# Gated cross-attention with a routed low-rank layer on one core: four in-order queues rearranged, the base weights' pieces spread over five heads

### Which function is being tuned?

```python
h_q = (rmsnorm(layernorm(x), ln_weight) @ w_q.T)       # 32 heads x 128
h_k = key_value_states @ w_k.T
h_v = key_value_states @ w_v.T
score = einsum('bqhd,bkhd->bhqk', h_q, h_k) + position_bias[None]
score = softmax(where(mask, score, -inf)); score = where(mask, score, 0.0)
attn = einsum('bhqk,bkhd->bqhd', score, h_v).reshape(b, lq, H * DH)
x = x + tanh(g_xattn[0]) * (layernorm(x) + attn @ w_out.T)
y = layernorm(x)
x = x + tanh(g_ffn[0]) * (y @ W_base.T + b_base + routed_low_rank_update(y))
```

### What was edited?

Seven edits, no arithmetic among them. (1) The five pieces "last" go with heads 26 to 30, one each, where heads 30 and 31 had two and three. (2) GpSimd makes the rest P6 of a finished pair ahead of scaling head h+2's first half, and P4 and P7 behind it as before. (3) In the groups that prepare output weights ScalarE does the three `wo_hi` behind the four `keep_u2`, not ahead. (4) In the heads ScalarE copies out both turned halves and rounds (or saves) the second attended half of head h at the end of its turn ahead of the second four exps of head h+2; it did that rounding at the start of the next turn, behind those exps. (5) In group 11 VectorE makes two output blocks ahead of one rest of output weights. (6) VectorE adds the first unit of "before" ahead of the row maxima of h+2's first half, and (7) the others of the first two items right behind these maxima, ahead of `sum_p7`, `block_lo` or `attn_rest`; where the items are tiles only (7) applies.

```diff
--- before.py
+++ after.py
@@ -330,8 +330,8 @@
 
 
         pieces_at = {h: [("head", h)] for h in STANDARD}
-        pieces_at[LAST - 1] += [("last", 0), ("last", 1)]
-        pieces_at[LAST] += [("last", 2), ("last", 3), ("last", 4)]
+        for i in range(C + 1):
+            pieces_at[LAST - 1 - C + i] += [("last", i)]
         split = [piece for h in STANDARD for piece in pieces_at[h]]
         piece_of_head = {h: split.index(("head", h)) for h in STANDARD}
 
@@ -775,10 +775,12 @@
                 for n in pieces_of(h):
                     piece_lo(n)
                 ahead = h + 2 < H and h > 0
+                if second:
+                    sum_lo(h - 1, S_P6)
                 if ahead:
                     scale_probs(h + 2, 0)
                 if second:
-                    for i in SUM_STEPS[1:]:
+                    for i in (S_P4, S_P7):
                         sum_lo(h - 1, i)
                 elif summed:
                     sum_lo(h - 1, S_P5)
@@ -964,12 +966,12 @@
                 if g > 1:
                     next_hi(g, S_P2)
                 next_hi(g, S_P5)
-                if g in W_TURNS:
-                    wo_hi(W_TURNS[g], (S_P1, S_P2, S_P5))
                 for t in range(PLACES):
                     keep_u2(g, t)
                 if g == 1:
                     next_hi(g, S_P2)
+                if g in W_TURNS:
+                    wo_hi(W_TURNS[g], (S_P1, S_P2, S_P5))
                 for t in range(PLACES):
                     keep_u3(g, t)
                 next_hi(g, S_P6)
@@ -1086,8 +1088,6 @@
             for h in range(H):
                 summed = h > 0 and by_seven(h - 1)
                 second = summed and of_pair(h - 1)[3]
-                if h > 0:
-                    second_half_rounded(h - 1)
                 if second:
                     sum_hi(h - 1, S_P6)
                 for n in pieces_of(h):
@@ -1102,11 +1102,10 @@
                 first_half_rounded(h)
                 if h + 1 < H:
                     copy_probsT(h + 1, 0)
+                    copy_probsT(h + 1, 1)
+                second_half_rounded(h)
                 if 0 < h and h + 2 < H:
                     exp_scores(h + 2, 1)
-                if h + 1 < H:
-                    copy_probsT(h + 1, 1)
-            second_half_rounded(LAST)
 
             def make_y(t):
                 act.wait_ge(f_pow, 2 * t + 2)
@@ -1534,9 +1533,10 @@
             g = GROUPS - 1
             next_lo(g - 1, S_P4)
             next_lo(g - 1, S_P3)
-            wo_lo(W_TURNS[g - 1], (S_P6, S_P7, S_P4, S_P3))
+            wo_lo(W_TURNS[g - 1], (S_P6, S_P7, S_P4))
             for t in (0, 1):
                 make_c11(g, t)
+            wo_lo(W_TURNS[g - 1], (S_P3,))
             ln_stage(g)
             for t in (0, 1):
                 make_c22(g, t)
@@ -1572,15 +1572,19 @@
                     sum_p5(h - 1)
                 if 1 < h and h + 1 < H:
                     prob_scales(h + 1, 1)
+
+                early = 1 if before and before[0][0] == "unit" else 0
+                for item in before[:early]:
+                    add_out(item)
                 if ahead:
                     negate_and_max(h + 2, 0)
+                for item in before[early:2]:
+                    add_out(item)
                 if second:
                     sum_p7(h - 1)
                     block_lo(h - 1, 1, S_P3)
                 elif h > 0 and not summed:
                     attn_rest(h - 1, 1)
-                for item in before[:2]:
-                    add_out(item)
                 if ahead:
                     prob_scales(h + 2, 0)
                 for item in before[2:]:
```

### What does the profiler show before the change?

One profiled execution on the slowest core, in us unless ns is written; L12 is line 12 of the kernel. 1 busy time (PEld: TensorE's weight loads), 2 busy tenths in 40 slices (PEclk: granted clock), 3 DMA queues, 4 the chain that ended last, 5 costly groups with the idle time before them and its releaser, 6 DMA issues.

```text
span 863.2 us, 13347 instructions
## 1 busy us (share of the span) xinstructions
PE 829.7 (96%) x4310; PEld 695.2 (81%) x4310; DVE 536.3 (62%) x1301; ACT 453.8 (53%) x1098; POOL 443.9 (51%) x321
## 2 busy tenths in 40 slices
PE   9999998999999999999999999899999998999897
PEld 7788787888888888878878887787888887888776
DVE  6976577634433585765643675677667766666574
ACT  4645363545445464635533766556665664545332
POOL 0286528162544536162513766666666666444465
PEclk9999999999999999999999999999999999999999
DMA  6456687856464455869679795877777667532011
GB/s 243 167 190 230 218 303 282 301 208 213 139 221 147 162 161 192 307 258 324 230 288 301 270 320 204 282 241 244 258 247 268 228 233 257 176 112 85 25 38 62
DMA packets 105827, 186.35 MB, mean 216 GB/s; under 512 B 8480, under 2 KB 50592, under 8 KB 105760
## 3 DMA queue, kind: packets, MB, share of 16 engines
q1 hardware_dynamic: 105760, 185.52, 62.0%
HBM read 114.71 MB, written 70.78 MB: 215 GB/s over the span
## 4 chain that ended last, share of the span: by engine, by line
PE 56%; DVE 16%; ACT 9%; POOL 8%; issue 5%; DMA 5%; ACTq 0%; SPq 0%; DVEq 0%; POOLq 0%
PE chain L1682 8%; PE chain L1684 8%; PE chain L1683 8%; PE extra L1682 6%; PE extra L1684 6%; PE extra L1683 6%; POOL forms L770 4%; ACT probs L987 4%; DVE probs L1403 3%; PE chain L1831 2%; PE chain L1866 2%; DMA wo_scr<-t_raw 2%; PE extra L1880 1%; PE extra L1883 1%; PE extra L1886 1%
## 5 line engine op out<-in xcount | busy, mean ns | idle before, releaser
L710 POOL TENSOR_TENSOR w_lo<-w_raw,w_hi 128x1024 fp32r<-128x1024 f32 x33 | 82.0, 2487 | 202.2 <-ACT w_hi L852 202.2
L987 ACT ACTIVATE probs<-probs,neg_max 128x128 f32<-128x128 f32 x256 | 99.5, 390 | 64.6 <-DVE neg_max L1403 64.6
L746 POOL TENSOR_TENSOR probs<-probs,prob_scale 128x512 f32<-128x512 f32 x64 | 66.6, 1040 | 97.7 <-DVE prob_scale L1414 96.2
L1682 PE MATMUL chain<-t_hi,w_hi 128*128 128x512 f32 x256 | 100.1, 391 | 1.3 <-ACT kept_u L884 1.3
L738 POOL TENSOR_TENSOR full_bias<-mask_bias,pos_bias 128x1024 f32<-128x1024 f32 x32 | 76.3, 2385 | 47.0 <-DVE neg_max L1403 28.8
L1684 PE MATMUL chain<-t_hi,w_lo 128*128 128x512 f32 x256 | 99.6, 389 | 0.0
L1683 PE MATMUL chain<-t_lo,w_hi 128*128 128x512 f32 x256 | 99.6, 389 | 0.0
L852 ACT ACTIVATE w_hi<-w_raw 128x1024 fp32r<-128x1024 f32 x59 | 62.4, 1060 | 70.6 <-PE extra L1684 58.9
L1682 PE MATMUL extra<-t_hi,w_hi 128*128 128x512 f32 x192 | 75.0, 390 | 1.0 <-DVE dve_out L1222 1.0
L1866 PEld LDWEIGHTS chain<-probsT,v 128*128 128x128 f32 x512 | 64.7, 191 | 12.5 <-issue 9.7
L1684 PE MATMUL extra<-t_hi,w_lo 128*128 128x512 f32 x192 | 74.7, 389 | 0.0
(11 more groups left out here) (219 smaller groups left out, 2070.7 us busy)
## 6 DMA issues: line engine op xcount, KB each, us to landing
w_ring<-wo_scr SPq DMA_DIRECT2D x35, 512.0 KB, 5.7
kT<-k_scr SPq DMA_DIRECT2D x32, 512.0 KB, 4.2
qT<-q_scr SPq DMA_DIRECT2D x32, 512.0 KB, 5.3
v<-v_scr SPq DMA_DIRECT2D x32, 512.0 KB, 4.4
v_scr<-dve_out SPq DMA_DIRECT2D x48, 256.0 KB, 4.1
k_scr<-dve_out SPq DMA_DIRECT2D x48, 256.0 KB, 2.4
q_scr<-dve_out SPq DMA_DIRECT2D x48, 256.0 KB, 3.5
wo_scr<-t_sum SPq DMA_DIRECT2D x20, 512.0 KB, 3.7
```

Source lines behind the costliest of these rows:

```text
L710: pool.tensor_tensor(w_lo[i][:, :], w_from[i][:, :], w_hi[i][:, :].bitcast(F32), ALU.subtract).then_inc(w_lo_made[i], 1)
L746: pool.tensor_tensor(probs[p][:, a:b, :], probs[p][:, a:b, :], prob_scale[:, p, a:b].unsqueeze(2).broadcast_to([P, HALF, P]), ALU.mult).th ...
L987: ins = act.activation(probs[p][:, b, :], probs[p][:, b, :], ACT.Exp, bias=neg_max[:, p, b:b + 1], scale=-1.0, accum_out=sums[:, p, b:b + 1])
L1682: pe.matmul(to, lh, rh, start=start, stop=False, skip_group_check=True)
```

### How long did it take before?

| | us |
|---|---|
| median of 3 runs (859.49 to 863.91) | 862.3 |
| profiled execution, its own time | 865.01 |
| span of its instructions | 863.2 |
| PE busy | 829.7 (96%) |
| PEld busy | 695.2 (81%) |
| DVE busy | 536.3 (62%) |
| ACT busy | 453.8 (53%) |
| POOL busy | 443.9 (51%) |
| mean granted TensorE clock | 0.996 |

### What happened to the run time?

The edit saved 3.0% of the run time.

The changed kernel takes **836.7 us** (median of 4 runs, 836.35 to 836.98) where the kernel before takes 863.1 (859.49 to 864.13): ratio 0.9701, 95% interval 0.9671 to 0.9731. The forecast was 838. The profiled execution went from 865.0 to 836.98 (span 863.2 to 835.2), -28.0 where the sum said -24.7.

A forecast was written before the change was run, and what follows sets the result against it. The prediction took a loop over the other engines, longer than TensorE's work, as the bound in the pairs. Terms summed to -24.7 us: 840.3 from the profiled 865.0, 837.6 from the median, so forecast 838, range 830 to 851.

The forecast's parts named there:

- The eight pairs, -12.0: Heads 8 to 23: eight pairs gain 1.5 us each, -12.0; bounds 1.7 each (-13.6) and nothing.
- The steps of the loop: From `keep_b12` to the next over ScalarE, VectorE and GpSimd, never TensorE: 20.5 us falls to 18.6, under TensorE's 18.8.
- The step -0.7 for edits 4, 6 and 7: In the pairs' loop: the sum P6 waits for unit adds done at 9.5 us, where it was 10.2.
- Heads 4 to 7, -4.5: Where units are not yet added: P4 waits fall from 3.5 us to 0.5 (-3.0), low clock goes (-1.5).
- Groups, -7.3: First stage: three `keep_u2` waits go, all but 0.2 of 4.8 us; low clock 1.7; group 11's output block 1.0.
- Head 24, -2.2: In head 24 the longest wait for a unit add, 2.3 us, goes: -2.2.
- The end, -2.3: At the end the wait for the last piece's rest, 2.3 us, goes: -2.3.
- Heads 26 to 29, +3.6: Exps behind `attend` make tile adds late for TensorE: about 0.9 us a head, +3.6; bounds 0 and 1.2 each.
- 1, the loop stays ahead: P6's rest may stay in the pairs' loop: TensorE waits 1.1 us more a pair, about 845 us; chance 0.17.
- 2, VectorE behind GpSimd: Two VectorE scales a pair held 0.6 us each by GpSimd's bias add: loop 19.8, about 845 us; chance 0.10.
- 3, slower: ScalarE's exps stand behind a late `attend`: loop 21.3 us or longer, at 22.3 the time is 871; chance 0.05.
- 4, given back: First stage and end gain, but each pair finds another wait of the same size: 856 to 862 us; chance 0.08.

### Why the prediction came out as it did

- **What bounds the kernel.** Right, and shown: one edit that touches no waited-for instruction gained most alone (edit 2), one that removed the largest row of waits gained nothing (6 and 7).
- **The eight pairs, -12.0.** This term missed by most. The period fell by 1.81 (20.46 to 18.65), -14.5 in eight, beyond the -13.6 that I had put as its bound and below the 18.8 to 19.2 that I had named as its sign. The steps of the loop held: first exps 4.03 behind `kept_b12` (4.1 reckoned), the unit adds ahead of the sum P6 done at 9.4 (9.5). Two errors of size add up. TensorE's own work is 18.65, not 18.8: I had the stall at 1.7. And I left 0.2 a pair in TensorE's hands for a loop that I reckoned at 18.6. The run without edit 2 shows the loop when it is longer than TensorE's work: 19.52. Less the 1.25 of edit 2 that is 18.3, an estimate, since in the change itself `attend` hides it; it may take the 1.25, as `kept_b12` waits 2.9 for GpSimd in that run. The step -0.7 for edits 4, 6 and 7 together measured -0.94 (20.46 to 19.52).
- **Heads 4 to 7, -4.5**: -4.3, partly by luck. The P4 waits fell from 3.5 to 0.4 (0.5 forecast), but the wait on P5 in head 7 grew from 0.5 to 1.3, which I had not forecast. The low clock put at 1.5 is gone, yet it belongs to the profiled execution: the run of edit 2 alone has the same P4 wait of 2.1 and 1.00 from 525 to 536 us.
- **Groups, -7.3**: -7.4 with edits 3 and 5 alone, -8.2 in the change, where the run to head 4 holds edits 4 and 7 too. The nearness is luck: against the run of edit 1 alone, whose first stage is that of before, edits 3 and 5 bring head 4 only 4.1 earlier (510.2 to 506.1). Part of this term belongs to the profiled execution and not to the kernel: the 1.7 us of low clock did not show in the profiles of two runs that left group 3 as it was, those of edit 4 alone and of edit 1 alone (granted clock 1.00 in the same 4 us of both; head 4 at 511.8 and 510.2).
- **Head 24, -2.2**: -16.9 less the pairs' 14.5 is -2.4.
- **The end, -2.3**: -2.8 in the change, -2.7 with edit 1 alone.
- **Heads 26 to 29, +3.6**: +4.0, and avoidable. Three of the four waits are 1.4 us, that of head 28 is 0.52, so the sign of 1 us or more held in three. (The chain as written ends the tile add at 756.8, not at 756.6.) The timelines of PE and DVE after, at the end of head 25 where head 26's items begin, show the queue that was reckoned:

```profile
714.75 0.60 PE L1933 MATMUL extra<-ident,acc_seven 128*128 128x128 f32 x4
716.79 0.50 PE L1884 MATMUL extra<-forms,attn_std 128*128 128x512 f32 x1 [1.44 <-DVE acc L1488]
```

```profile
714.83 0.18 DVE L1411 RECIPROCAL sums_inv<-sums 128x4 f32<-128x4 f32 x1 [2.37 <-ACT probs L989]
...
716.04 0.69 DVE L1488 TENSOR_TENSOR acc<-extra,acc 128x512 f32<-128x512 f32 x1
```

- **The sum against the median.** The sum came 3.3 us short against its own execution, and the forecast only 1.3 above the median: the profiled execution of before lay 1.9 above its median, and the low clock counted in the sum (3.2 us) was in it. The 862.3 from which I took the sum was itself 0.8 below the median of the four runs. A nearness of 1.3 us is partly luck.
- **Rivals.** *1, the loop stays ahead*: it did not. Its price, 845, was close to the 845.5 with edit 2 left out, partly by luck: the loop is 19.52 and not 19.9, TensorE's work 18.65 and not 18.8, so the pairs lose 0.87 each where I had 1.1. *2, VectorE behind GpSimd*: in the loop of the pairs it did not come, and its mechanism is real. The two engines after, at the same place:

```profile
600.74 2.40 POOL L738 TENSOR_TENSOR full_bias<-mask_bias,pos_bias 128x1024 f32<-128x1024 f32 x1
...
609.27 2.40 POOL L738 TENSOR_TENSOR full_bias<-mask_bias,pos_bias 128x1024 f32<-128x1024 f32 x1
```

```profile
603.04 0.18 DVE L1411 RECIPROCAL sums_inv<-sums 128x4 f32<-128x4 f32 x1 [0.84 <-ACT probs L989]
603.25 0.16 DVE L1413 TENSOR_TENSOR prob_scale<-sums_inv,row_scale 128x4 f32<-128x4 f32 x1
...
610.39 0.69 DVE L1445 SCALAR_TENSOR_TENSOR kept_s<-chain,kept_s 128x512 f32<-128x512 f32 x1
```

The bias add ends at 603.14 and the scale starts 0.11 us later, at 0.16 us where it was 0.82: it slipped past. The sum at 610.39 ran at its usual 0.69 inside the next bias add (609.27 to 611.67). The Trainium skill, "SBUF — State Buffer", section "Who interferes with whom", says that a VectorE instruction with at most one SBUF input, outside the 2-port modes, does not contend with GpSimd. The row of the sum agrees, as one of its two inputs is `chain`, a bank of PSUM. Outside the pairs it did come: one scale in each of heads 26 to 29 takes 0.58 to 0.77 us (the first starts at 718.24) and ends as GpSimd's rest of a piece does. Before had none there; TensorE shows no wait behind them. *3, slower*: the whole change is not. ScalarE does stand idle 1.22 us ahead of the rounding at 609.76, half of this rival's sign, but VectorE's next scale (reciprocal at 611.93) waits for no exps. Edit 4 alone is slower, but not by this mechanism: its period fell, and late tile adds made it slower. *4, given back*: no; the pairs found no other wait.

### What carries over to other kernels?

Ask of a stall whether a loop between the other engines sets the period: if it does, removing the waits alone moves them elsewhere, and the edit that pays may touch nothing that the busiest engine waits for. Parts of such a change must be judged together: made alone, these three change nothing that can be told (6 and 7), gain 10.6 us (2) and lose 5.7 (4), and each is worth 9 to 12 us when it is the last to be added. Look in each run at what the closing link of the loop waits for: two runs here gained the same 1.2 us by different links. Where a reordering pays only inside the loop, keep it out of the stretches that are not in it.

### What did the hardware show that I had not expected?

- **The clock after a stall.** The granted clock was 0.57 for 4 us behind a 2.5 us stall in group 3, and 1.00 there behind the same 2.5 us stall when edit 4 or edit 1 was made alone. Behind head 24's wait it was 0.81 and 0.72 in the run of edits 3 and 5; in the profile of before the stretch behind the same wait reads:

```profile
716.00:720.00 4.00, 3.01 (x14) 1.00 1.07 370
720.00:730.00 10.00, 10.00 (x66) 1.00 0.53 163
```

  In the run of edit 4 alone two equal waits of 2.0 us differ: 1.00 from 740 to 750 us behind the one that ends at 740.64, 0.83 from 750 to 760 behind the one that ends at 752.88. All of these lie between the two levels of 1.2 and 2.4 GHz, so they are means over a part at the lower one. Which execution falls and which doesn't was not settled. In the changed kernel, with no stall over 1.6 us on the list of waits, the mean over the span was 0.999.
- **How long VectorE is held.** A 0.16 us scale took, among others, 0.38, 0.58, 0.63 or 0.82 us in these runs. After, one starts at 690.29, takes 0.63 and ends at 690.92; GpSimd's rest that runs then (line 770) started at 689.61, took 1.29 and ended at 690.90. The price is what is left of GpSimd's instruction, so a shift of a fraction of a microsecond gives or takes it.
